# Softmax denominators of the second query half: three tiles summed by VectorE and added in by GpSimd, with the sums product at another place, and the work of a finished batch placed anew

### What does this kernel compute?

```python
# x: (4, 1024, 128) f32; 16 heads of 64
def attention(x, gamma, beta, w_qkv, w_out, b_out):
    qkv = (layernorm(x) * gamma + beta) @ w_qkv          # (4, 1024, 3 * 1024)
    q, k, v = to_heads(split(qkv))                       # (4, 16, 1024, 64)
    qr, kr = rotate(q), rotate(k)                        # rotary embedding
    probs = softmax(einsum('bhid,bhjd->bhij', qr, kr) * 64 ** -0.5)
    return einsum('bhij,bhjd->bhid', probs, v) (heads joined) @ w_out + b_out

def ffn(x, w_gate, w_up, w_down):                        # all three products with both
    h = silu(fp4(x) @ fp4(w_gate).T) * (fp4(x) @ fp4(w_up).T)   # operands rounded blockwise
    return fp4(h) @ fp4(w_down).T                        # to FP4 (blocks of 16)

x = x + attention(x, ...)
x = x + ffn(layernorm(x), ...)
```

### What was edited?

For half 1 VectorE now reduces tiles 2, 3, 4 like for half 0, in four pieces of 128x256 instead of two of 128x512; the last piece falls into the next pair. POOL adds five tiles of that half in four additions instead of six in five, and then adds `first_sum` to `psum_keys` in step 2 of the next pair. The sums product of half 1 makes four products instead of eight and moves from double step 1 to 3 of the next pair; its reciprocals move from double step 3 to 5, and POOL's normalising with them from step 9 to 13. SyncE issues the swaps of both rotary halves ahead of the gathering of half 1's sums. For a finished batch (pairs 8b+8 and on), statistics, seeds, scaling and rounding move to double step 5 or 1 of VectorE and step 14 of POOL, and the transposes "Y" of the rounded rows move from the double steps 7 of pairs 5 and 6 (of 8) to the double steps 4 and 7 of pair 7.

```diff
 COPIED = (0, 4, 6, 8, 12, 14)
-VECTOR_TILES = ((2, 3, 4), (0, 1))
+VECTOR_TILES = (2, 3, 4)
 POOL_LAG = 1
...
     UNITS = (
-        (("K", 0),), (("K", 1), ("S", 1)), (("K", 2), ("B", 1)), (("K", 3),),
+        (("K", 0),), (("K", 1),), (("K", 2), ("B", 1)), (("K", 3), ("S", 1)),
         (("V", 0),), (("V", 1), ("S", 0)), (("O", 0), ("B", 0)), (("O", 1),))
...
             return [("X", P // PPB + 1, d - 3)]
-        if P % PPB in (5, 6) and PPB < P < PAIRS and d == 7:
-            return [("Y", 2 * (P // PPB - 1) + P % PPB - 5, 0)]
+        if P % PPB == PPB - 1 and PPB < P < PAIRS and d in (4, 7):
+            return [("Y", 2 * (P // PPB - 1) + d // 7, 0)]
         return []
...
-    def pool_tiles(c):
-
-        return [jt for jt in range(JT) if jt not in VECTOR_TILES[c]]
+    pool_tiles = [jt for jt in range(JT) if jt not in VECTOR_TILES]
...
-        done = [sum(n <= jt for n in pool_tiles(c)) - 1 if jt >= 0 else 0]
-        return P * (2 * JT - 2 - sum(len(t) for t in VECTOR_TILES)) + c * (len(pool_tiles(0)) - 1) + max(done[0], 0)
+        return (len(pool_tiles) - 1) * (2 * P + c) + max(sum(n <= jt for n in pool_tiles) - 1, 0)
...
-        return 6 * P + (0, 4, 6)[c]
+        return 4 * (2 * P + c)
...
                 load_wout(F)
-                gather_sums(F, 1)
             if present(L):
                 swap_halves(L, 0)
+                swap_halves(L, 1)
             if present(F):
+                gather_sums(F, 1)
                 return_reciprocals(F, 1)
-            if present(L):
-                swap_halves(L, 1)
             if present(L) and present(L + 1) and L > 1:
...
             c, jt = i // JT, i % JT
-            if jt in VECTOR_TILES[c] or jt == pool_tiles(c)[0]:
+            if jt in VECTOR_TILES or jt == pool_tiles[0]:
                 return
             wait(pool, exp_done, STEPS * P + i + 1)
-            if jt == pool_tiles(c)[1]:
+            if jt == pool_tiles[1]:
                 if P > 0:
...
-        def add_vector_sum(P):
-            pool.wait_ge(key_part, parts_summed(P, 1))
-            pool.wait_ge(key_sum, keys_added(P, 0, JT - 1))
-            nc.gpsimd.tensor_tensor(psum_keys[:, 0], psum_keys[:, 0], first_sum[:, 0], ALU.add).then_inc(whole_sum, 1)
+        def add_vector_sum(P, c):
+            pool.wait_ge(key_part, parts_summed(P, c + 1))
+            pool.wait_ge(key_sum, keys_added(P, c + 1))
+            nc.gpsimd.tensor_tensor(psum_keys[:, c], psum_keys[:, c], first_sum[:, c], ALU.add).then_inc(whole_sum, 1)
...
                 y_scales(2 * b + 1)
-            if (P % PPB, i) == (4, 1):
+            if (P % PPB, i) == (4, 14):
                 scale_y(2 * b)
-            if (P % PPB, i) == (4, 5):
+            if (P % PPB, i) == (5, 14):
                 scale_y(2 * b + 1)
-            if (P % PPB, i) in ((5, 4), (6, 4)):
-                round_y(2 * b + P % PPB - 5)
+            if (P % PPB, i) in ((6, 14), (7, 14)):
+                round_y(2 * b + P % PPB - 6)
...
                 if i == 2 and present(F):
+                    add_vector_sum(F, 1)
+                if i == 2 and present(F):
                     normalise(F, 0)
...
                 if i == 9 and present(P):
-                    add_vector_sum(P)
-                if i == 9 and present(F):
+                    add_vector_sum(P, 0)
+                if i == 13 and present(F):
                     normalise(F, 1)
...
                 old, c, jt = (step_n - RING) // STEPS, ((step_n - RING) // JT) % 2, (step_n - RING) % JT
-                if jt in VECTOR_TILES[c]:
+                if jt in VECTOR_TILES:
                     act.wait_ge(key_part, parts_summed(old, c + 1))
                 else:
-                    act.wait_ge(key_sum, keys_added(old, c, max(jt, pool_tiles(c)[1])))
+                    act.wait_ge(key_sum, keys_added(old, c, max(jt, pool_tiles[1])))
             nc.scalar.activation(probs[:, step_n % RING], st[step_n % 2][:, :], ACT.Exp, scale=SCALE)\
...
                 if (P, d) == (LAST_P, 0):
-                    act.wait_ge(pv_ps, STEPS * PAIRS - JT + len(VECTOR_TILES[1]))
-                    act.wait_ge(key_part, 6 * PAIRS)
+                    act.wait_ge(pv_ps, STEPS * PAIRS - JT + VECTOR_TILES[0])
+                    act.wait_ge(key_sum, keys_added(PAIRS - 1, 1) + 1)
                     gate_tanh(0, (0,))
...
-        def three_tiles(P, q):
-            dve.wait_ge(exp_done, STEPS * P + VECTOR_TILES[0][-1] + 1)
+        def three_tiles(P, c, q):
+            dve.wait_ge(exp_done, STEPS * P + JT * c + VECTOR_TILES[-1] + 1)
             if P > 0 and q == 0:
-                dve.wait_ge(whole_sum, P)
+                dve.wait_ge(whole_sum, 2 * P + c - 1)
             a, part = q // 2, bass.ts(q % 2, QUARTER)
-            tiles = probs[:, VECTOR_TILES[0][0]:VECTOR_TILES[0][-1] + 1, a, part]
-            nc.vector.tensor_reduce(first_sum[:, 0, a, part], tiles.rearrange("p r n -> p n r"), AX.X, ALU.add)\
-              .then_inc(key_part, 1)
-
-        def two_tiles(P, a):
-            dve.wait_ge(exp_done, STEPS * P + JT + VECTOR_TILES[1][-1] + 1)
-            if P > 0 and a == 0:
-                filled(dve, ("S", P - 1, 1))
-            tiles = probs[:, VECTOR_TILES[1][0]:VECTOR_TILES[1][-1] + 1, a]
-            nc.vector.tensor_reduce(first_sum[:, 1, a], tiles.rearrange("p r n -> p n r"), AX.X, ALU.add)\
+            tiles = probs[:, VECTOR_TILES[0]:VECTOR_TILES[-1] + 1, a, part]
+            nc.vector.tensor_reduce(first_sum[:, c, a, part], tiles.rearrange("p r n -> p n r"), AX.X, ALU.add)\
               .then_inc(key_part, 1)
...
                     if present(P) and d == 4 and second:
-                        three_tiles(P, 2)
-                        three_tiles(P, 3)
+                        three_tiles(P, 0, 2)
+                        three_tiles(P, 0, 3)
+                    if present(P) and d == 7 and second:
+                        three_tiles(P, 1, 1)
+                    if present(F) and d == 0 and second:
+                        three_tiles(F, 1, 3)
                     N, u = maxima_at(P, d, second)
...
                     if d in (2, 3):
-                        three_tiles(P, d - 2)
-                    if d in (5, 6):
-                        two_tiles(P, d - 5)
-                if d == 3 and present(F) and present(P):
+                        three_tiles(P, 0, d - 2)
+                    if present(P) and d == 6:
+                        three_tiles(P, 1, 0)
+                    if present(P) and d == 7:
+                        three_tiles(P, 1, 2)
+                if d == 5 and present(F) and present(P):
                     reciprocals(F, 1)
...
                 half_statistics(n // 2, n % 2)
-            if P in (2, 3) and d == 4:
+            if P in (2, 3) and d == 5:
                 seed_shift((ln_rstd, ln_tmp2)[P - 2], ATTENTION_ROWS, P - 1)
-            if P in (2, 3) and d == 7:
+            if P in (2, 3) and d == 5:
                 seed((ln_rstd, ln_tmp2)[P - 2], ATTENTION_ROWS)
...
                 return
-            if (P % PPB, d) in ((1, 5), (1, 7)):
+            if (P % PPB, d) in ((1, 1), (1, 5)):
                 read_out(dve, ("O", PPB * b + PPB - 1, 1))
-                half_statistics(b, d // 7)
-            if (P % PPB, d) == (2, 4):
+                half_statistics(b, d // 5)
+            if (P % PPB, d) == (2, 5):
                 seed_shift(ln_rstd, batch_rows(b), b + 3)
-            if (P % PPB, d) == (2, 7):
+            if (P % PPB, d) == (2, 5):
                 seed(ln_rstd, batch_rows(b))
...
                     maxima_y(g)
-                if (P % PPB, d) == (3, 7):
+                if (P % PPB, d) == (4, 1):
                     reciprocals_y(g)
-                if (P % PPB, d) == (4 + g % 2, 5):
+                if (P % PPB, d) == (5 + 2 * (g % 2), 5):
                     exponents_y(g)
-                if (P % PPB, d) == (4 + g % 2, 7):
+                if (P % PPB, d) == (6 + g % 2, 5):
                     constants_y(g)
...
         over_pairs(pair)
-        dve.wait_ge(pv_ps, STEPS * PAIRS - JT + len(VECTOR_TILES[1]))
-        dve.wait_ge(key_part, 6 * PAIRS)
+        dve.wait_ge(pv_ps, STEPS * PAIRS - JT + VECTOR_TILES[0])
+        dve.wait_ge(key_sum, keys_added(PAIRS - 1, 1) + 1)
...
             bank(("S", F, c))
-            if c == 0:
-                pe.wait_ge(whole_sum, F + 1)
-            else:
-                pe.wait_ge(key_part, parts_summed(F, 2))
-                pe.wait_ge(key_sum, keys_added(F, 1, JT - 1))
-            parts = (psum_keys,) if c == 0 else (first_sum, psum_keys)
-            for part in parts:
-                for j in range(4):
-                    a, quarter = j // 2, bass.ts(j % 2, QUARTER)
-                    last = mm(ms[32 * j:32 * j + 32, 0:QUARTER], ones[:, 0:32], part[:, c, a, quarter],
-                              start=part is parts[0], stop=part is psum_keys)
+            pe.wait_ge(whole_sum, 2 * F + c + 1)
+            for j in range(4):
```

(3 more changed lines are left out.)

### What does the profiler show before the change?

One profiled execution on the slowest core, in us unless ns is written; L12 is line 12 of the kernel. 1 busy time (PEld: TensorE's weight loads), 2 busy tenths in 40 slices (PEclk: granted clock), 3 DMA queues, 4 the chain that ended last, 5 costly groups with the idle time before them and its releaser, 6 DMA issues.

```text
span 1510.0 us, 27777 instructions
## 1 busy us (share of the span) xinstructions
PE 1437.1 (95%) x10281; PEld 762.1 (50%) x10281; DVE 1213.9 (80%) x1632; ACT 919.0 (61%) x1398; POOL 1347.2 (89%) x789
## 2 busy tenths in 40 slices
PE   4799999999999999999999999999999999999686
PEld 2345555555554555555555455555555555554455
DVE  7888887777878888887788887878788888774886
ACT  2366666666666676666666666766666666664443
POOL 3599999989899999999889999999999999986695
PEclk9899999999999999999999999999999999999898
DMA  5211121121112111111111211212221111100001
GB/s 145 48 39 50 36 51 43 49 51 50 41 35 50 46 42 50 44 48 51 50 45 30 50 46 40 51 42 50 50 50 41 35 50 44 39 17 24 1 21 35
DMA packets 69206, 67.24 MB, mean 45 GB/s; under 512 B 26512, under 2 KB 52432, under 8 KB 69072
## 3 DMA queue, kind: packets, MB, share of 16 engines
q1 hardware_dynamic: 69072, 65.46, 17.2%
HBM read 29.25 MB, written 2.62 MB: 21 GB/s over the span
## 4 chain that ended last, share of the span: by engine, by line
PE 73%; POOL 14%; DVE 7%; issue 3%; ACT 2%; DMA 0%; POOLq 0%; SPq 0%; ACTq 0%; DVEq 0%
PE po L1261 24%; PE st L1248 20%; PE mx L1309 9%; PE ms L1289 7%; POOL psum_keys L412 7%; PE ms L1341 3%; PE ms L1274 3%; PE ms L1330 3%; POOL kq L550 1%; DVE negmax L933 1%; PE ms L1317 1%; POOL queries_lo L563 1%; PE st L1400 1%; POOL probs L433 1%; POOL probs L432 1%
## 5 line engine op out<-in xcount | busy, mean ns | idle before, releaser
L412 POOL TENSOR_TENSOR psum_keys<-psum_keys,probs 128x1024 f32<-128x1024 f32 x224 | 533.2, 2381 | 43.6 <-ACT probs L681 18.8
L681 ACT ACTIVATE probs<-st 128x1024 f32<-128x1024 f32 x512 | 497.6, 1028 | 120.7 <-PE st L1248 116.3
L1261 PE MATMUL po<-probs,v 128*64 128x512 f32 x2048 | 483.5, 593 | 0.0
L933 DVE TENSOR_REDUCE negmax<-mx 128x2 f32<-128x1024 f32 x322 | 393.1, 1221 | 96.2 <-PE mx L1309 95.7
L1261 PEld LDWEIGHTS po<-probs,v 128*64 128x64 f32 x2048 | 141.7, 137 | 219.0 <-issue 165.1
L935 DVE TENSOR_REDUCE negmax<-mx 128x1 f32<-128x512 f32 x186 | 128.4, 690 | 141.5 <-PE mx L1309 141.0
L1309 PE MATMUL mx<-keys_hi,queries_hi 64*128 64x512 f32 x1016 | 229.5, 448 | 12.3 <-DVE negmax L933 6.4
L1248 PE MATMUL st<-queries_hi,keys_lo 64*128 64x512 f32 x1024 | 202.2, 391 | 0.0
L1248 PE MATMUL st<-queries_lo,keys_hi 64*128 64x512 f32 x1024 | 201.8, 390 | 0.0
L1248 PE MATMUL st<-queries_hi,keys_hi 64*128 64x512 f32 x1024 | 201.4, 390 | 0.0
L1309 PEld LDWEIGHTS mx<-keys_hi,queries_hi 64*128 64x128 f32 x1016 | 95.8, 185 | 161.0 <-issue 98.5
(11 more groups left out here) (185 smaller groups left out, 1913.1 us busy)
## 6 DMA issues: line engine op xcount, KB each, us to landing
kq<-sin_part SPq DMA_DIRECT2D x256, 128.0 KB, 2.4
rsum<-recips SPq DMA_DIRECT2D x128, 128.0 KB, 2.9
wqkv<-in_L_attn_w_qkv_dram SPq DMA_DIRECT2D x32, 192.0 KB, 2.8
resid<-in_L_attn_x_dram SPq DMA_DIRECT2D x4, 512.0 KB, 7.8
wout<-in_L_attn_w_out_dram SPq DMA_DIRECT2D x32, 64.0 KB, 2.5
out_dram<-resid SPq DMA_DIRECT2D x8, 256.0 KB, 2.3
sums<-sums_kept SPq DMA_DIRECT2D x64, 4.0 KB
spread<-sums SPq DMA_DIRECT2D x64, 4.0 KB, 1.6
```

Of the source, the lines that this page charges most:

```text
L412: nc.gpsimd.tensor_tensor(psum_keys[:, c], first, probs[:, (STEPS * P + i) % RING], ALU.add)\
L681: nc.scalar.activation(probs[:, step_n % RING], st[step_n % 2][:, :], ACT.Exp, scale=SCALE)\
L933: nc.vector.tensor_reduce(out, banks[:, :], AX.X, ALU.max, negate=True).then_inc(mx_free, 1)
L1261: last = mm(po[HD * a:HD * a + HD, :], v[:, P % 2, KEY_ORDER[jt], HD * a:HD * a + HD], probs[:, step_n % RING, a], start=(jt == 0), stop=( ...
```

### How fast was the old version?

| what | before |
|---|---|
| time, median of 3 runs | 1512.1 us (1511.99 to 1512.59) |
| the profiled execution: time, span | 1511.85 us, 1510.0 us |
| TensorE (PE) busy | 1437.1 us, 95% |
| POOL busy | 1347.2 us, 89% |
| VectorE (DVE) busy | 1213.9 us, 80% |
| ScalarE (ACT) busy | 919.0 us, 61% |
| chain that ended last | PE 73%, POOL 14%, DVE 7%, issue 3%, ACT 2% |
| POOL L412, adding a tile | 288 times, 2.38 us each |
| DVE L951, three tiles, 128x256 out of 128x768 | 128 times, 1.031 us each |
| DVE L959, two tiles, 128x512 out of 128x1024 | 64 times, 1.23 us each |
| granted TensorE clock over the span | 0.985 |

### What did the forecast say?

Outside finished batches' work TensorE was taken to bound the kernel, busy 40.97 of 41.00 us. The sum was 1512.1 - 13.8 (removed products) - 4 + 4.5 (finished batches) = 1498.8; predicted 1499 us, range 1493 to 1508.

### Faster or slower?

The kernel needs nearly the same time, 0.22% less.

The changed kernel takes 1508.41 us (median of 10 runs, 1506.22 to 1510.48), the kernel before 1512.05 us (10 runs, 1509.92 to 1512.99): ratio 0.9978, 95% interval 0.997 to 0.9986. It is faster by 3.6 us (0.24%), where 13 us had been forecast, and it lies just above the forecast range. The profiled execution of the changed kernel took 1510.48 us, the slowest of its ten, so its span (1508.7 us) flatters the kernel before by some 2 us.

A forecast was written before the change was run, and what follows sets the result against it.

The forecast's parts named there:

- a net 0.5 us: Finished batches: most of some 5 us of waits goes (4 us), a similar loss comes back in pair 7 (4.5 us).
- Four products less save 0.43 us in each of 32 pairs, 13.8 us.: TensorE, half 1's sums: four of eight products removed, unit 0.57 us instead of 1.00, 13.8 us less in 32 pairs.
- The later normalising just fits, by 0.4 us.: POOL, after its addition: normalising ends at 720.05 us, TensorE's unit O starts at 720.45, so it just fits.
- POOL's total stays and VectorE has room, off the path.: POOL: one addition less, one more of the same size; VectorE: 1.7 us more in a pair, 34.3 of 41 us.
- In the finished batches the waits go and come back, 4 us against 4.5.: Finished batches: most of some 5 us of waits goes; about 1.5 us a batch comes back in pair 7.
- other side: POOL misses unit O, TensorE waits 0.8 us in each of 32 pairs, giving 1523.9 us; chance of slower 0.09.

The follow-up runs named there:

- the batch work alone: The kernel before, with only the finished batches' work (statistics, seeds, scaling, rounding, transposes Y) at its new places: 1528.22 us, ratio 1.0106 to the kernel before.
- POOL's order changed: The changed kernel with POOL's two small y_scales after half 1's normalising and the bias of batches 1 to 3 in step 14 of pair 0: 1505.53 us.

### Why the prediction missed: the saving was real, but only where TensorE alone set the pace

The prediction was 1499 us (1493 to 1508). Faster was right, but by 3.6 us instead of 13. It rested on this: what leaves the queue of TensorE, the busiest engine, leaves the time, and work moved to the others is free as long as it comes in time. That step failed on both sides. With the four removed products of each pair put back into the changed kernel it took 1518.8 instead of 1508.4 us, so they are worth 10.4 us and not 13.8. And that kernel, with TensorE's old number of products, is 6.7 us slower than the kernel before: the new order of the other work, for which the sum had a net 0.5 us, costs 6.7 us.

In what follows a pair of heads has two halves, 0 and 1, each ended by ScalarE's copy of the attention product `po`; "S" is TensorE's product that makes the softmax sums, "O" its output projection, X and Y are transposes, and a batch is eight pairs. Point by point:

**"Four products less save 0.43 us in each of 32 pairs, 13.8 us."** The term was too large. Per undisturbed pair it is right: half 0 went from 20.91 to 20.46 us. But with each of the four remaining products made twice, which gives TensorE its old load, only 7.1 us came back up to the last copy, where 31 x 0.45 = 14.0 were possible. In eleven halves TensorE no longer set the pace, and there the saved time turned into a longer wait (pair 23's half 1: 24.05 us, and 22.54 with the products back). A row that shows TensorE busy 40.97 of 41.00 us bears the saving for that stretch, not for the stretches beside it.

**"The later normalising just fits, by 0.4 us."** For a pair without other work it fits with more room than forecast: the chain of POOL's operations is as long as computed, but it starts about 1.8 us earlier against the unit O than in the rows of the kernel before, and the margin is 2.3 us. (The forecast said that POOL may run earlier, and did not count on it.) The pairs with other work are where it fails. In pairs 11, 19 and 27 POOL is about 2 us late after 14 small layernorm operations, two small scalings of 0.75 us together use up the rest, and each pair takes 0.7 us more. With the scalings behind the normalising, and the bias out of the pairs that round, the changed kernel took 1505.5 us instead of 1508.4 (ratio to before 0.9956, interval 0.9943 to 0.997). The margin had been computed for the plain pair alone.

**"POOL's total stays and VectorE has room, off the path."** The totals came out about as forecast (POOL 1347 to 1346 us; VectorE 1214 to 1262 us, 48 us more where 1.7 us a pair, 54 us, were forecast), but totals don't say when. Pairs 0 to 3, 10, 18 and 26 have statistics or the seeds of a square root on VectorE close to the new pieces, and lose 4.1 us in all. With VectorE's pieces of half 1 made of two tiles instead of three, 1.4 us of it went (pairs 0 and 1 in the trace), though the whole time stayed at 1509.4 us; so VectorE's load as such is a small part.

**Not foreseen: two units on one bank.** The sums product moved beside the transposes X (double step 3 of pairs 5, 13 and 21), which share its PSUM bank, so the transposes wait for ScalarE's copy of the sums:

```profile
PE ms L1373 <- ACT sums_kept L702: 1.5, 3, 0.5
```

These are TensorE's waits in the changed kernel (us in total, times, the longest); the pairs lose 1.7 us there. The two kernels with the sums product in double step 1, the one before and the one with the batch work alone, have no such wait. It was to be read in the diff.

**"In the finished batches the waits go and come back, 4 us against 4.5."** Right as a balance, with sizes too small: up to the last-but-one copy 6.8 us went and 6.6 came back, and 1.0 us more in the last half. With the batch work put back the changed kernel took 1507.3 us, about 1 us less than with it moved (0 to 2 us). But it is right only beside the later product. The batch work at its new places in the kernel before takes 1528.2 us, 16 us more, since POOL's rounding then delays the additions for which the sums product, still in double step 1, waits.

**The end of the kernel had no term in the sum.** There POOL's addition of `first_sum` and the moved rounding are on the path: the last sums product starts 2.7 us earlier than before, where the last attention product ends 5.4 us earlier. With the addition left out for the last pair alone the kernel took 1506.9 us, 1.5 us less, and the wait ahead of the last sums product was 0.56 us instead of 2.90. The rounding has its share too: with it back at its old place, and the addition there, the wait was 1.97 us.

By the copies of `po` in the two profiled executions the account is: 0.45 x 31 = 14.0 us saved; 3.1 + 1.0 + 2.0 + 1.7 = 7.8 us lost in pairs with other work, less 0.2 for the batches' balance, which leaves 6.4 us at the last-but-one copy. The last half costs 1.0 and the wait for the last sums product 2.7 more, which leaves 2.7 us. The rest of the kernel, with the same products in all, varies by about as much from one profile to the next (123.7 to 126.8 us from the last sums product to the end, in eight kernels): 1.3 us remain at the end of the two profiled executions, and 3.6 us by the medians. **The main cause of the small gain is that the new order of work on VectorE and POOL and on the shared PSUM bank makes TensorE wait, 6.7 us in all with its old number of products, in the pairs with extra work and at the end, and that in those places the removed products save nothing: 10.4 us are left of 13.8.** The "other side" that was named, POOL missing the unit O, is a true mechanism, but of 0.7 us in three pairs, not of 0.8 us in 32.

What stays open is how much of the end is the clock. TensorE's wait of 2.9 us there was followed by products of up to 1.54 us, twice the 0.76 us of the same shape otherwise, and the stretch from the start of the last copy of `po` to the end took 124.4 to 129.9 us in the profiles of the eight kernels. No run holds the clock there fixed, and 126.6 us were measured behind a wait as long (2.96 us, with POOL's order changed). That pairs 10, 18 and 26 lose by the place of the batch work is shown, as they lose nothing with it put back; that it is the seeds among this work is laid to them by the trace alone, as is the loss of pair 3. No run puts the transposes X and the sums product apart, and none joins the changes that helped.

### What carries over to other kernels?

When work is moved so that a wait "just fits", list every kind of iteration with extra work on that engine (prologue, batch ends, last one), and price the margin in each: here the plain iteration kept 2.3 us, and three others lost 0.7 us each. Work that is taken from the busiest engine is worth its full duration only where that engine sets the pace; running the removed instructions again in place measures that in one run. And two moves that each lean on the other have to be priced together: alone, one of them cost 16 us here, with the other 1 us.

### What did the runs show of the hardware?

A wait of TensorE can be dearer than its length. After the wait of 2.90 us at 1380 us the granted clock of the window 1380 to 1390 us was 0.83 (1.00 before), and the first two 128x352 products took 1.54 and 1.09 us instead of 0.86 and 0.76: from 1383.0 to 1385.7 us the clock was 0.50, the lower of its two levels, 1.2 instead of 2.4 GHz. After a wait of 0.56 us there, and after one of 1.97 us, it stayed at 1.00. It isn't peculiar to the end of a kernel: with the batch work alone moved, TensorE waited 2.67 us at 691 us, in the midst of full pairs, and then was busy for 3.69 of 3.70 us at a clock of 0.54. That half took 25.23 us instead of 20.92: 4.3 us for a wait of 2.7. The waits of 2.02 and 2.21 us of the same kernel had no such sequel. The length alone does not decide it: behind a wait of 2.47 us for VectorE near 1400 us the clock fell in the changed kernel (at 1399.4 us) and did not in the kernel before. The Trainium skill, TensorE: Matmul & The Clock Gate, section "What's actually happening", states that the clock is gated by how busy TensorE has been recently; the rows agree.

A tiny VectorE operation can take as long as a POOL instruction. The two seed operations of 24 columns, moved side by side in double step 5, took this (changed kernel, timeline):

```profile
163.85 2.37 POOL L408 TENSOR_TENSOR psum_keys<-probs 128x1024 f32<-128x1024 f32 x1
163.93 2.33 DVE L1066 TENSOR_SCALAR ln_columns<-ln_columns 128x24 int32<-128x24 int32 x1
...
166.17 2.39 POOL L546 TENSOR_TENSOR kq<-kq 128x1024 f32<-128x1024 f32 x1
...
166.29 2.30 DVE L1071 TENSOR_SCALAR ln_columns<-ln_columns 128x24 int32<-128x24 int32 x1
...
169.25 0.50 PE L1305 MATMUL mx<-keys_hi,queries_hi 64*128 64x512 f32 x2 [1.48 <-DVE negmax L933]
```

Each ends with the POOL instruction beside it. On 8 columns the same lines take 0.17 us with POOL idle (at 1418 us) and 1.6 to 2.3 us in pairs 10, 18 and 26, with POOL busy. VectorE lost 4.6 us in a row, and TensorE waited 1.48 us for the row maxima behind them. The Trainium skill, SBUF — State Buffer, section "Terms", states that VectorE and GpSimd share one pair of SBUF ports under an exclusive lock held for the whole instruction; the trace agrees for these operations. VectorE's reductions aren't held up so: the 256 pieces of 128x256 out of 128x768 take 1.03 us in the mean and none over 1.06, with POOL busy beside them. So such small operations are cheap only where POOL is idle, which in this kernel, with POOL busy 89% of the span, is rare: put one at a time where VectorE has 2.4 us to lose.
